# Sums of squares per head at four places of a gated linear attention slot, in place of two heads at two places

### What does this kernel compute?

```python
def _l2norm(u, eps=1e-12):
    n = jnp.sqrt(jnp.sum(u * u, axis=-1, keepdims=True))
    return u / jnp.maximum(n, eps)
q = _l2norm((x @ Wq).reshape(Bb, Tt, H, DK))
k = _l2norm((x @ Wk).reshape(Bb, Tt, H, DK))
v = (x @ Wv).reshape(Bb, Tt, H, DV)
alpha = jax.nn.sigmoid(x @ Wg).reshape(Bb, Tt, H, DK)
def step(S, qkva):
    q_t, k_t, v_t, a_t = qkva
    S = a_t[..., None] * S + k_t[..., None] * v_t[:, :, None, :]
    o_t = jnp.einsum('bhkv,bhk->bhv', S, q_t)
    return (S, o_t)
```

### What does the change do?

`sums_of_squares` takes one head per call. It waits for the squares of that head alone, checks the buffers' other users only at the first head of a group, and signals `ss_full` only after the second head, so that VectorE and GpSimd see the same two signals for each pair. In the slot, the q sums move from one place (behind the fourth projection, right ahead of scores step 4) to two: head 0 ahead of the first state update and scores step 3, head 1 ahead of the fourth projection. The k sums stay between scores steps 5 and 6, but `spread_norms` now stands between head 0 and head 1. The prologue calls the two heads one after the other.

```diff
-            def sums_of_squares(P, i, n_x):
-
-                pe.wait_ge(sq_full, P * 4 + (i + 1) * HP)
-                if i == 0:
+            def sums_of_squares(P, i, h, n_x):
+
+                pe.wait_ge(sq_full, P * 4 + i * HP + h + 1)
+                if i == 0 and h == 0:
 
                     pe.wait_ge(xt_evac, n_x)
                     pe.wait_ge(x_lo, n_x)
                     await_count(pe, qn_done, P * HP)
-                else:
+                elif h == 0:
 
                     await_count(pe, s_done, (P - 1) * HP * (NC - 1))
-                for h in range(HP):
-                    for c in range(NC):
-                        col = h * NC + c
-                        for n in range(NB):
-                            lo = c * C + n * SB
-                            mm = nc.tensor.matmul((nb_ps, su_ps)[i][n * SB:(n + 1) * SB, col:col + 1],
-                                                  sq_sb[:, i * HP + h, lo:lo + SB], ones_wide[:, 0:1], start=True, stop=True)
-                mm.then_inc(ss_full, 1)
+                for c in range(NC):
+                    col = h * NC + c
+                    for n in range(NB):
+                        lo = c * C + n * SB
+                        mm = nc.tensor.matmul((nb_ps, su_ps)[i][n * SB:(n + 1) * SB, col:col + 1],
+                                              sq_sb[:, i * HP + h, lo:lo + SB], ones_wide[:, 0:1], start=True, stop=True)
+                if h == HP - 1:
+                    mm.then_inc(ss_full, 1)
...
                     if has_next:
                         project(next_p, P + 1, wk, 2)
+                        sums_of_squares(P + 1, 0, 0, n_x)
                     if has_prev:
                         state_updates(1 - par, P - 1, 0)
                     scores(par, P, 3)
                     if has_prev:
                         state_updates(1 - par, P - 1, 1)
                     if has_next:
+                        sums_of_squares(P + 1, 0, 1, n_x)
                         project(next_p, P + 1, wk, 3)
-                        sums_of_squares(P + 1, 0, n_x)
                     scores(par, P, 4)
...
                     scores(par, P, 5)
                     if has_prev:
                         outputs_of_state(prev_p, P - 1, 0)
                     if has_next:
-                        sums_of_squares(P + 1, 1, n_x)
+                        sums_of_squares(P + 1, 1, 0, n_x)
                         spread_norms(1 - par, P + 1)
+                        sums_of_squares(P + 1, 1, 1, n_x)
                     scores(par, P, 6)
```

More of the change, by code:

```diff
@@ L715, in _ @@
             mm.then_inc(fold_pe, 1)
-            sums_of_squares(0, 0, 1)
+            for h in range(HP):
+                sums_of_squares(0, 0, h, 1)
             pe.wait_ge(fold_sb, 4)
@@ L732, in _ @@
             pe.wait_ge(fold_bias, 1)
-            sums_of_squares(0, 1, 1)
+            for h in range(HP):
+                sums_of_squares(0, 1, h, 1)
             spread_norms(0, 0)
```

### What does the profiler show before the change?

The page is one execution under the profiler, slowest core; times in us unless marked ns, Lnnn a source line. Parts: engine busy times, 40 slices in busy tenths (PEclk is TensorE's granted clock), DMA queues, the critical chain, the costliest instruction groups (busy, mean ns, idle before and its releaser), DMA issues.

```text
span 1832.7 us, 81575 instructions
## 1 busy us (share of the span) xinstructions
PE 1694.1 (92%) x35591; PEld 1403.5 (77%) x35591; DVE 1462.5 (80%) x3326; ACT 1076.9 (59%) x2352; POOL 605.3 (33%) x470
## 2 busy tenths in 40 slices
PE   6999999999999999999999999999979999999996
PEld 5788887878888878788887887887757767777674
DVE  4877888787878888787787887887858888888886
ACT  5665555655665556556565665555546656666563
POOL 3322232222222322232222322232215454554544
PEclk9999999999999999999999999999989999999998
DMA  7000000000000000000000000000012231322311
GB/s 213 4 10 9 4 9 4 9 4 9 5 8 10 4 9 4 9 4 9 9 4 9 4 9 4 9 4 9 4 59 74 95 116 58 116 79 95 116 53 64
DMA packets 38129, 60.80 MB, mean 33 GB/s; under 512 B 3080, under 2 KB 24848, under 8 KB 37776
## 3 DMA queue, kind: packets, MB, share of 16 engines
q1 hardware_dynamic: 37776, 55.59, 9.0%
HBM read 46.93 MB, written 4.46 MB: 28 GB/s over the span
## 4 chain that ended last, share of the span: by engine, by line
PE 70%; DVE 12%; issue 8%; ACT 6%; POOL 2%; DMA 1%; DVEq 0%; SPq 0%; ACTq 0%; POOLq 0%
PE bank L539 9%; PE bank L672 8%; PE bank L541 8%; PE bank L540 8%; PE bank L627 7%; PE bank L682 5%; PE bank L658 5%; PE bank L630 5%; PE bank L579 5%; PE bank L589 4%; PE bank L646 3%; PE bank L615 3%; DVE v_sb L1517 2%; DVE kt_sb L1510 2%; ACT v_sb L972 2%
## 5 line engine op out<-in xcount | busy, mean ns | idle before, releaser
L471 POOL TENSOR_TENSOR rn_sb<-ss_sb,expo 128x8 f32<-128x8 f32 x128 | 213.6, 1669 | 787.1 <-DVE ss_sb L1272 787.1
L1227 DVE TENSOR_TENSOR qq_sb<-qq_sb,tot_sb 128x512 f32<-128x512 f32 (+1 forms) x384 | 261.9, 682 | 188.6 <-PE bank L627 150.3
L1227 DVE TENSOR_TENSOR k_sb<-k_sb,tot_sb 128x512 f32<-128x512 f32 (+1 forms) x384 | 324.5, 845 | 5.8 <-PE bank L630 5.6
L997 ACT ACTIVATE at_sb<-diag_sb 32x256 f32<-32x256 f32 x256 | 106.0, 414 | 169.9 <-DVE diag_sb L1239 165.2
L972 ACT ACTIVATE v_sb<-bank,rn_sb 128x128 f32<-128x128 f32 x512 | 139.5, 383 | 83.2 <-PE bank L541 80.4
L627 PEld LDWEIGHTS bank<-qq_sb,k_sb 128*32 128x32 f32 x12288 | 128.1, 110 | 59.1 <-issue 43.8
L627 PE MATMUL bank<-qq_sb,k_sb 128*32 128x16 f32 x12288 | 148.9, 185 | 23.0 <-issue 21.6
L961 ACT ACTIVATE a_sb<-bank 128x512 f32<-128x512 f32 x128 | 76.5, 599 | 154.6 <-PE bank L541 148.3
L672 PE MATMUL bank<-v_sb,at_sb 128*128 128x128 f32 x1024 | 151.8, 292 | 4.9 <-DVE res L1279 2.9
L507 POOL TENSOR_TENSOR wq_lo<-v_sb,wq_hi 128x512 fp32r<-128x512 f32 x80 | 108.9, 1365 | 122.6 <-ACT wq_hi L1120 122.6
L507 POOL TENSOR_TENSOR wk_lo<-v_sb,wk_hi 128x512 fp32r<-128x512 f32 x80 | 110.2, 1381 | 114.5 <-ACT wk_hi L1120 114.5
(11 more groups left out here) (191 smaller groups left out, 4297.1 us busy)
## 6 DMA issues: line engine op xcount, KB each, us to landing
ew_raw<-cw_dram SPq DMA_DIRECT2D x32, 768.0 KB, 6.3
x_nat<-in_L_attn_x_dram SPq DMA_DIRECT2D x16, 256.0 KB, 3.3
x_nat<-x_all SPq DMA_DIRECT2D x16, 256.0 KB, 2.6
ew_raw<-cw_dram SPq DMA_DIRECT2D x16, 256.0 KB, 3.7
e_sb<-cw_dram SPq DMA_DIRECT2D x16, 256.0 KB, 7.0
out_dram<-k_sb SPq DMA_DIRECT2D x16, 256.0 KB, 2.3
ew_raw<-in_L_ffn_exp_w_dram SPq DMA_DIRECT2D x3, 512.0 KB, 4.7
qq_sb<-in_L_attn_Wq_dram SPq DMA_DIRECT2D x1, 512.0 KB, 3.9
```

Of the source, the lines that this page charges most:

```text
L471: nc.gpsimd.tensor_tensor(rn_sb[par][:, i, :, :].rearrange("p h c -> p (h c)"), ss_sb[:, i * G:(i + 1) * G], expo[:, 0:G], ALU.pow).then_i ...
L1227: return nc.vector.tensor_tensor(view, view, by, ALU.mult)
```

### How long did it take before?

| | before |
|---|---|
| median of 3 runs | 1831.86 us (1828.76 to 1832.57) |
| profiled execution, its own time | 1834.5 us |
| its span | 1832.7 us |
| TensorE (PE) busy, share of the span | 1694.1 us, 92% |
| VectorE (DVE) busy | 1462.5 us, 80% |
| ScalarE (ACT) busy | 1076.9 us, 59% |
| GpSimd (POOL) busy | 605.3 us, 33% |
| mean granted clock of TensorE | 0.986 |
| attention slots | from the start to about 1317 us |
| instruction queue q8 | 283 packets, 4.64 MB |

### What happened to the run time?

Run time stayed within half a per cent, down by 0.43%.

The kernel with the change takes 1822.32 us (median, 1819.77 to 1829.22) beside 1831.22 us (1824.40 to 1834.68) for the one before: ratio 0.9957, 95% interval 0.9945 to 0.9969. It is faster by 0.43% by the ratio and by 8.9 us between the two medians, less than half of the 18 us that were forecast. The profiled execution took 1822.32 us, its span is 1820.6 us.

What follows compares the result with a forecast made beforehand. TensorE was taken to bound the attention slots. Of 40.3 us of "issue" about 20 us would go, less 2 us of side costs: 1831.9 - 18 = 1814 us, range 1802 to 1829.

Steps and rivals of the forecast that it cites:

- TensorE bounds the slots and VectorE hardly holds it: Attention slots: TensorE is busy almost throughout, most of its idle time waits for no engine, and VectorE costs it 0.8 us.
- the 0.8 us at score step 6: TensorE's wait for VectorE at score step 6, given as the reason most of the gain reaches the end.
- the idle time called "issue" is a lack of instructions: Sums and score steps 3 to 5: short instructions are used up faster than brought in; typical stall 0.4 to 1.2 us.
- the standstill of 1.20 us: TensorE standing still after the dense sums, placed by the prediction in the middle of score step 4.
- half of 40.3 us of standstills would go, 20 us: Score steps 3 to 5 and the sums: about half of 20.9 + 19.4 us goes; smaller stalls stay, some move.
- the two lines: Source lines of score steps 3 to 5 and of the sums of squares, with 20.9 us and 19.4 us of "issue".
- 2 us cover the side costs: Whole kernel: 2 us taken off the gain for extra semaphore waits and places where VectorE then sets the pace.
- The change leaves TensorE's work as it is: Attention slots: TensorE's work stays; bursts are only halved, with longer matmuls between, so instructions last about 1 us longer.
- VectorE's clamp might wait for the later k sums: Clamp only 0.2 us behind the k sums: 0.15 us in each of 64 slots, 10 us more, 1842 us; slower: chance 0.09.

### Why was the prediction wrong: the direction right, the gain forecast at twice its size?

The forecast was 1814 us, 18 us less than before; the change took the kernel from 1831.22 to 1822.32 us (ratio 0.9957, 0.9945 to 0.9969).

**The main cause.** Parting the sums of squares keeps TensorE from running out of instructions, and that gained; but parting the q sums put them as narrow matmuls between full ones, four changes of width more in every slot, and this gave most of it back. With only the k sums parted the kernel took 0.9932 of the time before (0.9907 to 0.9957), with only the q sums parted 1.0030 (1.0011 to 1.0049). The whole gain is that of the k sums, where the second half runs into the narrow score step 6 and no change of width is added.

**That TensorE bounds the slots and VectorE hardly holds it** was right. TensorE was busy 92% before and 94% after. Its largest wait for VectorE was not the 0.8 us at score step 6 that the prediction names but 2.9 us, for a layer-norm buffer, and 1.4 us after, each summed over a line between 20 and 1320 us. One wait for VectorE hides among the idle time called "issue": at the first q projection for the next sequence TensorE waits for the low part of its x, 2.9 us in all before and 5.5 us after.

**That the idle time called "issue" is a lack of instructions** was right for most of it, and was argued only from its place in the densest runs (one line was misread: the standstill of 1.20 us came behind 58 of the 64 records of score step 4, not in its middle). The traces show it: all 49 standstills over 0.4 us of the kernel before, those short waits for x set aside, lie on a grid of about 126 matmuls and as many weight loads, which is what one 16 KB packet of the instruction queue holds, and each ends 1.2 to 1.6 us behind such a packet. With 128 instructions more in the prologue and not one other in the slots, two standstills moved from 97 and 75 records behind the start of the k sums to 34 and 12.

**That half of 40.3 us of standstills would go, 20 us,** was too small. The idle time that the profile lists at the two lines fell by 24.6 us, to 15.7 us. Over the three stretches of the slot that hold the sums and the work between them it fell from 0.80 to 0.24 us a slot, 34 us. And the listed idle time is not all: about 0.16 us of each standstill is booked as busy, and in those stretches there were 32 in place of 89, about 9 us; and the granted clock fell to 1.2 GHz for some us behind several of the longest, which cost about 12 us of full clock from 60 us on before and nothing after. Slot by slot, what stands above the length of slots with no wait fell by 0.79 us in 63 slots, about 50 us in the two profiled executions.

**That 2 us cover the side costs** (more waits on semaphores, and places where VectorE sets the pace) is the step that failed. "The change leaves TensorE's work as it is" was taken as "it takes as long as before". The term was about 35 us: the stretch with the q sums, in slots with no wait at all, grew from 5.02 to 5.57 us, 0.14 us for each of four more changes between matmuls of 128 and of 32 weight columns. With two changes more it took 5.28 us, with none more but just as many pieces 4.97 us, so it is neither the waits on semaphores nor the number of pieces. (Full and narrow matmuls differ in more than their weight columns here: a narrow one also writes only 32 partitions. No run separates the two.) By the Trainium skill ("TensorEngine Tiling (Array Packing)", "Key Properties"), changing the tiling mode drains TensorE; the traces agree that the change costs, and put it at 0.13 to 0.14 us. That a drain is what happens inside the engine no run here can show.

So two terms were mis-sized in opposite directions, 20 us for about 50 and 2 us for about 35, and the sum, 12 us between the two spans and 9 us between the medians, came out at half of the forecast. That the time still fell inside the range of 1802 to 1829 us is luck: the two errors largely cancelled.

**That VectorE's clamp might wait for the later k sums** happened in few slots: it waited for the k sums 9 times after, 5.1 us in all, and 3 times before, 1.3 us. In a slot looked at, the sums ended at about 818.04 us and the clamp stood at 818.46 us, with no wait ahead of it.

What stays open: how much of a gain is clock and how much is idle time on a given chip. With only the k sums parted the mean granted clock was 0.990 in five runs, beside 0.986 in 18 runs of the kernel before; that is some 7 of the 14 us gained, by estimate from the two shares. But with only the q sums parted it rose too, to 0.989, and the kernel was slower, so the clock alone decides nothing. The kernel before ran at 1831, 1822 and 1847 us on three occasions. Only the ratios beside runs on the same chip are to be trusted.

### What carries over to other kernels?

Where TensorE is the limit and runs hundreds of short matmuls, look for "issue" inside the bursts: if it comes back at multiples of about 126 matmuls with their weight loads, the burst outruns the supply, and longer matmuls between two halves help. Put each half where it touches matmuls of the same width, since every change between 128 and 32 weight columns cost 0.13 to 0.14 us here and is booked as busy time. Compare stretches from start to start in undisturbed slots and disturbed ones apart; the sum of busy time hides both effects.

### What did the runs show of the hardware that was not expected?

- A change between full and narrow fp32 matmuls costs TensorE 0.13 to 0.14 us with no idle time shown: 5.02, 5.28 and 5.57 us for four, six and eight changes.
- The next block of instructions came late by up to 1.5 us in the slots (by 0.94 us and more at 16 places before, between 60 and 1310 us, at 3 after), although a slot of 20.5 us has about 1048 matmuls and weight loads, so that 252 of them last 4.9 us on the average. The standstills over 0.4 us ended 1.2 to 1.6 us after a 16 KB packet of the instruction queue had been moved, in 49 of 49 cases before.
- A standstill of about 1 us in an engine that is otherwise busy throughout can be followed by some us at half the clock: after 1.08 us eight matmuls took 1.97 us in place of 1.09 us. It did so behind six of those 16 before and behind none of the three after (0.97 and 0.98 us).
- Idle time that the profile ends with "issue" can still be a wait for another engine: 13 waits at one projection before and 15 after each ended 0.10 us after VectorE had finished the operand that the program waits for there.
